# The attention weights of a fused attention, sampling, GRU and RK4 kernel are turned by a transposing DMA instead of TensorE

### Which function is being tuned?

```python
# x (64, 64, 512), cond (64, 512); 16 heads of 32
xn = rms_norm(x, g_norm) * (1.0 + scale) + shift          # scale, shift from cond
q, k, v = split_heads(xn @ W_qkv)                         # q, k normed per head
logits = einsum('bhqd,bhkd->bhqk', q, k) * d ** (-0.5)
attn = softmax(logits, axis=-1)                           # P, 64 x 64 for each batch and head
o = einsum('bhqk,bhkd->bhqd', attn, v)
x = x + o + o @ W_out
x = x + linear_sample(x, grid_from(cond))                 # gather of two taps along the last axis
x = x + gru(cond, x, W_ih, W_hh, b_ih, b_hh)              # 64 steps
x = x + rk4(cond, cond, x, coupling, bias)                # 64 steps
```

### What does the change do?

For pairs 0 to 29 TensorE no longer turns P. After GpSimd has normed P, ScalarE writes its high f16 half and GpSimd its low half into SBUF (halves, 128 x 2,048 f16, 512 KB). One transposing DMA on the SP queue turns both halves into PT at the start of the next slot. The mix of those pairs waits for that DMA. The last two pairs keep the old way. The tile halves takes the place where the split pieces of W_ih lay; these move into the room of two of the four staging buffers, so that weights are now staged in two buffers and loaded one slot ahead rather than two.

```diff
-    split = [front[:, 2 + u, :].bitcast(F16).rearrange("p (i n) -> p i n", i=2) for u in range(2)]
+    halves = front[:, 2:4, :].rearrange("p v n -> p (v n)").bitcast(F16).rearrange("p (i s k) -> p i s k", i=2, k=T)
...
-    stage = [room[k % 2][:, (2 + k // 2) * D:(3 + k // 2) * D] for k in range(4)]
+    stage, split32 = ([room[v][:, (2 + k) * D:(3 + k) * D] for k in range(2)] for v in range(2))
+    split = [a.bitcast(F16).rearrange("p (i n) -> p i n", i=2) for a in split32]
...
         def load_wr(k):
-            if k < 4:
+            if k < 2:
                 sp.wait_ge(cp_lo, KC)
                 sp.wait_ge(wo_lo, KC)
-            need(sp, wr_lo, k - 3)
-            sp.dma_start(stage[k % 4], wr_source(k)).then_inc(wr_in[k % 4], 16)
+            need(sp, wr_lo, k - 1)
+            sp.dma_start(stage[k % 2], wr_source(k)).then_inc(wr_in[k % 2], 16)
+
+        def turn_p(p):
+            sp.wait_ge(pl_done, p.n + 1)
+            need(sp, mix_done, p.n)
+            sp.dma_start_transpose(PT[:, :, :, :].rearrange("p i j n -> p (i j) n"), halves.rearrange("p i s k -> p (i s k)"))\
+                .then_inc(pt_in, 16)
...
         def slot(pair, i):
+            if p := pair(-2):
+                turn_p(p)
             if p := pair(3):
                 load_x(p)
...
-            if 0 <= i + 2 - WR_FROM < WR_PIECES:
-                load_wr(i + 2 - WR_FROM)
+            if 0 <= i + 1 - WR_FROM < WR_PIECES:
+                load_wr(i + 1 - WR_FROM)
...
+        def low_halves(p):
+            pool.wait_ge(ph_done, p.n + 1)
+            nc.gpsimd.tensor_tensor(halves[:, 1, :, :], S[:, :, :], halves[:, 0, :, :], ALU.subtract).then_inc(pl_done, 1)
...
             if p := pair(-1):
                 norm_p(p)
+                if p.n <= N2.n:
+                    low_halves(p)
...
+        def high_halves(p):
+            act.wait_ge(p_done, p.n + 1)
+            need(act, pt_in, p.n * 16)
+            a(halves[:, 0, :, :], S[:, :, :]).then_inc(ph_done, 1)
...
         def exps(p, lo, hi):
             act.wait_ge(mn_done, p.n + 1)
-            need(act, p_T, p.n)
+            need(act, pl_done, p.n)
...
-            if p := pair(-2):
-                high_p(p, 0)
-                high_p(p, 1)
...
             if 0 <= i - WR_FROM < WR_PIECES:
                 high_wr(i - WR_FROM)
+            if p := pair(-1):
+                high_halves(p)
...
-            if p := pair(-2):
-                low_p(p, 0)
-                low_p(p, 1)
...
         def turn_qk(p):
             pe.wait_ge(qn_done, p.n * 2 + 2)
-            need(pe, pt_ready, p.n - 1)
+            need(pe, qk_ready, p.n)
...
         def mix(p, b):
             if b == 0:
                 if p.n == 0:
                     pe.wait_ge(cp_lo, KC)
-                pe.wait_ge(pt_ready, p.n + 1)
+                if p.n <= N2.n:
+                    pe.wait_ge(pt_in, 16 * (p.n + 1))
+                else:
+                    pe.wait_ge(pt_ready, p.n - N2.n)
...
-                                  PT[rows_, k, h // 2, (r % 2) * T:(r % 2 + 1) * T], start=(t == 0), stop=(t == 2))
+                                  PT[rows_, k, r // 2 * KC + c, (r % 2) * T:(r % 2 + 1) * T], start=(t == 0), stop=(t == 2))
...
-            if p := pair(-2):
-                turn_p(p)
```

More of the change, by code:

```diff
@@ L234, in attention_and_sampling @@
         sem(n) for n in ("cp_in", "wo_in", "wo_plus", "wo_hi", "wo_lo", "cT_done", "cp_hi", "cp_lo", "wr_hi", "wr_lo"))
-    wr_in = [sem(f"wr_in{k}") for k in range(4)]
+    wr_in = [sem(f"wr_in{k}") for k in range(2)]
+    ph_done, pl_done, pt_in = sem("ph_done"), sem("pl_done"), sem("pt_in")
     wih_out = [sem(f"wih_out{u}") for u in range(2)]
@@ L507, in high_wr @@
         def high_wr(k):
-            act.wait_ge(wr_in[k % 4], 16 * (k // 4 + 1))
+            act.wait_ge(wr_in[k % 2], 16 * (k // 2 + 1))
             wr_free(act, k)
-            a(wr_piece(k, 0), stage[k % 4], scale=WS).then_inc(wr_hi, 1)
+            a(wr_piece(k, 0), stage[k % 2], scale=WS).then_inc(wr_hi, 1)
         def high_wv(k):
@@ L553, in high_v @@
             a(Vt[p.u][:, 0, :], psQ[:, 2, :]).then_inc(v_hi, 1)
+        def high_halves(p):
+            act.wait_ge(p_done, p.n + 1)
+            need(act, pt_in, p.n * 16)
+            a(halves[:, 0, :, :], S[:, :, :]).then_inc(ph_done, 1)
         def high_p(p, h):
-            act.wait_ge(p_T, p.n + 1)
+            act.wait_ge(p_T, p.n - N2.n)
             need(act, mix_done, p.n)
@@ L694, in _ @@
         squares_qk(N0, 1)
-        high_p(N2, 0)
         guess(NP + 1, QK)
-        high_p(N2, 1)
         high_v(N0)
@@ L745, in build @@
                     need(dve, samp_done, p.n * 2 + b - 1)
+                elif b == 1:
+                    for u in range(2):
+                        dve.wait_ge(wih_out[u], 3 * KC // 2 * 16)
                 if p.n == 0:
@@ L788, in low_p @@
         def low_p(p, h):
-            dve.wait_ge(pt_hi, p.n * 2 + h + 1)
+            dve.wait_ge(pt_hi, (p.n - N1.n) * 2 + h + 1)
             lo = v.tensor_tensor(PT[:, 1, 4 * h:4 * h + 4, :], psA[:, h, :].rearrange("p (j n) -> p j n", n=PART),
@@ L800, in subtract_least @@
             dve.wait_ge(mn_done, p.n + 1)
-            need(dve, p_T, p.n)
+            if p.n == N0.n:
+                dve.wait_ge(p_T, 1)
+            else:
+                need(dve, pl_done, p.n)
             v.tensor_tensor(S[:, :, :], psB[:, :, :].rearrange("p h (s k) -> p (h s) k", k=T),
@@ L852, in low_wr @@
             wr_free(dve, k)
-            v.scalar_tensor_tensor(out=wr_piece(k, 1), in0=stage[k % 4], scalar=WS, in1=wr_piece(k, 0),
+            v.scalar_tensor_tensor(out=wr_piece(k, 1), in0=stage[k % 2], scalar=WS, in1=wr_piece(k, 0),
                                    op0=ALU.mult, op1=ALU.subtract).then_inc(wr_lo, 1)
@@ L1033, in _ @@
         means(QK, N0, None)
-        low_p(N2, 0)
         newton(NP + 1, QK)
-        low_p(N2, 1)
         scale_qk(N0)
@@ L1082, in turn_qk @@
             pe.wait_ge(qn_done, p.n * 2 + 2)
-            need(pe, pt_ready, p.n - 1)
+            need(pe, qk_ready, p.n)
+            if p.n == 0:
+                pe.wait_ge(cond_kept, 1)
             for n in range(2):
@@ L1113, in turn_p @@
             pe.wait_ge(p_done, p.n + 1)
-            need(pe, qk_ready, min(p.n + 2, NP))
+            need(pe, qk_ready, NP)
+            if p.n == N0.n:
+                pe.wait_ge(pt_ready, 1)
             for j in range(HEADS // 2):
-                c, h = j // 2, j % 2
                 last = nc.tensor.transpose(psA[:, j // 4, j % 4 * PART:(j % 4 + 1) * PART],
-                                           S[:, h * 8 + 2 * c:h * 8 + 2 * c + 2, :].rearrange("p h k -> p (h k)"), ident[:, :])
+                                           S[:, 2 * j:2 * j + 2, :].rearrange("p h k -> p (h k)"), ident[:, :])
             last.then_inc(p_T, 1)
@@ L1281, in _ @@
         project(N0, 1)
-        turn_p(N2)
         project(N0, 2)
```

### What did one profiled run look like?

How to read it: one execution, slowest core, us unless ns; L and a number is a source line. 1 busy time by engine, 2 the same in 40 slices (tenths; PEclk the granted TensorE clock), 3 DMA queues, 4 the chain that set the end, 5 groups by cost and what they waited for, 6 DMA issues and landing times.

```text
span 1565.3 us, 95993 instructions
## 1 busy us (share of the span) xinstructions
PE 1511.4 (97%) x42395; PEld 1347.4 (86%) x42395; DVE 1360.1 (87%) x3317; ACT 943.3 (60%) x2884; POOL 688.2 (44%) x853
## 2 busy tenths in 40 slices
PE   5999999999999999899999999999999999999994
PEld 3577777777777777899999999999999999999994
DVE  7988888888888888589989899989998999899997
ACT  6677776777777764355555555555555555555553
POOL 2455555555555554434343434334343434334331
PEclk8999999999999999999999999999999999999998
DMA  6112221222222213000000000000000000000001
GB/s 226 40 58 58 63 58 56 62 65 70 73 70 77 63 33 111 23 11 15 13 14 15 15 14 12 16 15 14 13 13 15 15 14 12 15 15 15 13 13 16
DMA packets 106658, 59.87 MB, mean 38 GB/s; under 512 B 77369, under 2 KB 91873, under 8 KB 106241
## 3 DMA queue, kind: packets, MB, share of 16 engines
q1 hardware_dynamic: 106160, 53.71, 13.2%
q10 hardware_dynamic: 80, 0.02, 0.0%
HBM read 33.71 MB, written 11.60 MB: 29 GB/s over the span
## 4 chain that ended last, share of the span: by engine, by line
PE 92%; DVE 3%; issue 2%; ACT 0%; DMA 0%; SPq 0%; POOL 0%; POOLq 0%; DVEq 0%; ACTq 0%
PE psB L1390 34%; PE psA L1419 15%; PE psQ L1108 14%; PE psA L1424 7%; PE psQ L1149 7%; PE psO L1179 5%; PE psO L1167 2%; PE psA L1117 2%; PE psB L1131 2%; PE psA L1086 2%; PE psB L1188 1%; DMA vrows<-in_L_cond_g_k 0%; DVE Wx L837 0%; DVE room L751 0%; PE psQ L1204 0%
## 5 line engine op out<-in xcount | busy, mean ns | idle before, releaser
L1390 PE MATMUL psB<-first,Wx 128*128 128x64 f16 x9216 | 290.9, 193 | 3.3 <-issue 2.4
L1419 PE MATMUL psA<-ts,Cp 128*128 128x64 f16 x8192 | 283.0, 193 | 11.1 <-ACT ts L1458 10.8
L1390 PE MATMUL psB<-first,Whh 128*128 128x64 f16 x9072 | 286.4, 193 | 0.7
L1390 PEld LDWEIGHTS psB<-first,Wx 128*128 128x128 f16 x9216 | 278.2, 98 | 4.2 <-issue 3.9
L1390 PEld LDWEIGHTS psB<-first,Whh 128*128 128x128 f16 x9072 | 273.7, 98 | 1.5 <-issue 1.4
L1108 PE MATMUL psQ<-Wx,front 128*128 128x512 f16 x1152 | 267.4, 382 | 4.6 <-DVE front L914 3.9
L1458 ACT ACTIVATE ts<-qst 128x256 f16<-128x256 f32 x192 | 80.1, 417 | 314.5 <-DVE qst L1561 314.5
L1419 PEld LDWEIGHTS psA<-ts,Cp 128*128 128x128 f16 x8192 | 258.0, 98 | 12.5 <-ACT ts L1458 11.7
L1108 PEld LDWEIGHTS psQ<-Wx,front 128*128 128x128 f16 x1152 | 110.7, 98 | 122.3 <-DVE front L914 4.1
L1424 PE MATMUL psA<-ts,Cp 128*128 128x64 f16 x4096 | 162.4, 193 | 0.0
L1699 POOL TENSOR_TENSOR en<-rz,dn 128x256 f32<-128x256 f32 x64 | 46.7, 729 | 256.6 <-issue 255.8
(11 more groups left out here) (192 smaller groups left out, 3021.6 us busy)
## 6 DMA issues: line engine op xcount, KB each, us to landing
front<-in_x SPq DMA_DIRECT2D x32, 256.0 KB, 2.6
rows<-rows_dram SPq DMA_DIRECT2D x64, 128.0 KB, 2.9
out<-ot SPq DMA_DIRECT2D x512, 16.0 KB, 1.8
x<-x SPq DMA_DIRECT2D x29, 224.0 KB
Whh<-in_L_cond_W_qkv SPq DMA_DIRECT2D x12, 256.0 KB, 6.7
room<-in_L_cond_W_hh SPq DMA_DIRECT2D x12, 256.0 KB, 3.0
room<-in_L_cond_W_ih SPq DMA_DIRECT2D x12, 256.0 KB, 2.8
wih_dram<-front SPq DMA_DIRECT2D x12, 256.0 KB, 3.0
```

The lines of the kernel that those rows point to most:

```text
L1390: last = mm(o, W_[:, i, c, g * PART:(g + 1) * PART], src[:, j, c, :], start=False, stop=False, skip_group_check=True)
L1419: mm(psF[:, s % 2, m, :], Cp[:, i, c, m * PART:(m + 1) * PART], ts_[:, 0, c, :], start=(c == 0 and m == 0 and i == 0), stop=False, skip_gr ...
```

### What were the times without the change?

| what | value |
|---|---|
| median of 3 runs | 1569.72 us (1569.50 to 1570.03) |
| the profiled execution | 1567.16 us, span 1565.3 us |
| PE busy | 1511.4 us, 97% of the span |
| DVE busy | 1360.1 us, 87% |
| ACT busy | 943.3 us, 60% |
| POOL busy | 688.2 us, 44% |
| P's transposes on the chain that ended last (PE psA L1117) | 2% |

### What happened to the run time?

The kernel needs nearly the same time, 0.46% less.

| what | before | with the change |
|---|---|---|
| median, 17 runs each | 1570.03 us | 1562.37 us |
| lowest to highest | 1566.51 to 1576.93 us | 1557.18 to 1569.19 us |
| ratio (95% interval) | | 0.9954 (0.9940 to 0.9967) |
| the profiled execution, its span | 1567.16 us, 1565.3 us | 1563.63 us, 1561.8 us |
| PE, DVE busy | 1511.4, 1360.1 us | 1497.7, 1366.2 us |

The change is worth about 7 us, 0.5%, where 27 were forecast; the gain is small but clear of the noise. In the profiled executions the recurrences start at 635.31 us instead of 644.76, 9.5 us earlier. That the two profiled spans differ by only 3.5 us lies behind that point: from the first product with W_hh to the end the kernel before took 950.3 us and the changed one 956.3, with the same code there, and the six kernels of the experiments between 946.2 and 954.0.

What follows compares the result with a forecast made beforehand. The prediction took TensorE to bound the attention stage: 1569.7 us, less 30.6 for the transposes of 30 pairs, plus 4 for GpSimd's later modulate and x1's move, gave about 1543 us, range 1538 to 1596.

Steps and rivals of the forecast that it cites:

- TensorE bounds the stage, and its eight transposes of P leave it: Attention stage: TensorE's chain has no gap in an 18.61 us slot; removing 1.02 us of transposes gains at most 30.6 us.
- The other engines are not on the chain, so what they gain or lose there is worth nothing: Attention stage: ScalarE's and VectorE's copies of the halves out of PSUM go too, off TensorE's chain, worth nothing by themselves.
- GpSimd's modulate would start 0.5 us later: Attention slots: GpSimd's modulate starts some 0.5 us later, x1's move with it; a few microseconds may return, 4 summed.
- the move of x1: Attention slots: x1 moves with GpSimd's later modulate; the two together add 4 us to the forecast time.
- The transfer lands 4 to 5 us after its issue, within 5.3 us, and nothing waits: Before the mix: the 512 KB transfer, issued about 1.7 us into the slot, lands in 4 to 5 us; about 5.3 available.
- The strongest way to slower: Transfer before the mix: landing after 9 us costs 56 us against 30.6, about 1595 us; chance of slower 0.37.

### Why the prediction gave too high a gain

The main cause: the low half of P that GpSimd now computes (2.13 us in every slot) held back VectorE, which had hardly any time to spare, and VectorE then held back TensorE; at the start of the pipeline the same op also lay in the chain from P to the mix. With that one op left out for all pairs but the first, so that the result lacks these low halves, the changed kernel took 1545.07 us instead of 1562.37, ratio to the kernel before 0.9837 (0.9820 to 0.9853) instead of 0.9954, and nearly the whole forecast gain was there. A slot is one round of the pipeline, from one turning of q and k on TensorE to the next; 25 of them, from 110 to 564 us, are steady. In the profiled executions the last turning of q and k came 12.6 us earlier without the op: 8.2 us of it lie in the steady slots, 3.8 before them.

**TensorE bounds the stage, and its eight transposes of P leave it.** Right: in the undisturbed slots of the changed kernel TensorE needs 17.69 us instead of 18.61. That is 0.92 us a slot where 1.02 were taken: the chain of waits gives the piece from the end of the scores to the end of the transposes, and the next matmuls overlap that end (by start times, 315.36 to 316.29, it is 0.93). Over 30 pairs the most to be had was 27.6 us, not 30.6. A small miss.

**The other engines are not on the chain, so what they gain or lose there is worth nothing.** Here the prediction failed. It saw that VectorE loses two copies and that GpSimd's modulate would start 0.5 us later, priced the latter at a few microseconds (4 us with the move of x1), counted the new low half only as a delay of the transfer, and did not ask what VectorE runs while it runs. It runs a build, a part of the one-hot matrix for the sampling: an op with one tensor and one scalar operand, on f16 rows in SBUF. The first build of a slot took 0.34 us in every slot of the kernel before and up to 1.28 us against the new op; in a slot where it took 1.12 it ended 0.15 us after that op. The mean of all builds went from 538 to 663 ns, eight in a slot, so 1.0 us, and a small op on the means from 0.19 to 0.77, which together is more than the two copies of 0.69 us that VectorE saves. VectorE was 86% busy before in that stage and 89% after. In about every second slot it had no pause left: the scores waited for its low half of q and k (0.15 us more), and the output projection for its low half of the mixed values. Such slots took 18.3 to 19.0 us. The mean was 18.15 instead of 17.69, and 25 such slots make 11.4 us. The Trainium skill, in "SBUF — State Buffer", section "Who interferes with whom", says of a VectorE op in a two-port mode against GpSimd that "Whoever issues first gets the shared pair for the whole instruction; the other **fully blocks**", and counts tensor_scalar, the kind of op that a build is, among those that can run in such a mode; the trace agrees, in that GpSimd's op starts first (309.72 against 310.88 us) and the build ends with it.

What is shown and what is read: that the op is the cause in the steady slots is shown by two kernels whose mix did not depend on its transfer. With the op their mean slot was 18.12 us, without it 17.72, and the kernels took 1555.82 and 1546.72 us. With the transfers left out, or half their bytes, it stayed at 18.02 and 18.05 us. That the op acts through the builds is read from the traces. With the transfers left out, each of the 12 slots of 18.4 us had a first build of 1.20 us or more and each of the 13 slots of 17.7 us one of 0.34 or 0.35, and in a long slot VectorE worked for over 9 us without a pause up to the op that the output projection waited for. No wait of TensorE in the steady slots names GpSimd or ScalarE. The op on the means did no harm by itself: it took 1.01 us even where the mean slot was 17.72 us.

**The transfer lands 4 to 5 us after its issue, within 5.3 us, and nothing waits.** The size was right, 4.6 us in the middle, but some took up to 6.2 us. In 25 slots eight weight loads waited 7.4 us for it in all, and in four of these slots, the longest, the matmuls stood still for 3.7 us. Little of that is time lost, as VectorE's lateness makes the same slots long: with the mix made independent of its transfer the mean slot stayed at 18.12 us, and with half the bytes, where no mix waited, at 18.05. So the wait was worth about 0.1 us a slot. The strongest way to slower that the prediction named, a transfer of 9 us, did not occur.

**The start of the pipeline was left out.** The first pairs have no full TensorE list to hide behind, and the steps from P to the mix follow one another there. In the chain of the changed kernel in its third slot GpSimd's low half, the transfer and the mix stand end to end:

```profile
71.75 2.14 POOL front L427
73.91 5.71 DMA PT<-front
79.67 0.82 PE psO L1191 x48
```

The fourth turning of q and k started at 92.0 us instead of 87.0, though two sets of transposes were already gone. A mix that did not wait for its transfer brought this to 87.6 us, leaving out the low half to 88.2, and the first two pairs turned by TensorE to 86.2, though that kernel paid 3 us in the next slot; its ratio was 0.9929 (0.9913 to 0.9946) against 0.9954 (0.9940 to 0.9967).

The ledger at the stage's end: 4.1 us lost by 110 us, 11.6 gained in 25 slots, 2.0 in the rest, 9.5 in all; measured as a whole, 7. The rest of the kernel, whose code is the same, varied by up to 10 us between profiled executions.

It stays open why some slots with a transfer have gaps, up to 1.3 us, in which TensorE waited for nothing that the profile shows; the kernel without transfers did not have them. The mean of the slots was 18.02 us without the transfers and 18.12 with them, but the two kernels' times, 1556.5 and 1555.8 us, do not differ beyond their spread. No kernel left out VectorE's builds while GpSimd's op stayed, and none let another engine compute the low half.

### What carries over to other kernels?

When work is moved off the bounding engine, price what it becomes on the engines that take it by what runs beside it, slot by slot, and not by their idle share: GpSimd was busy for 55% of this stage, and yet one more op on it cost VectorE 1.0 us a slot in its builds alone. Find the engine with the next least slack and ask which of its ops will now meet the new one. And when two waits stand in one slot, remove them one at a time and look at the slot's length: only that tells which is the limit and which merely ends there. The total of a row of waits does not: the weight loads of the output projection waited 8.0 us in all for VectorE in the changed kernel and 7.5 us in one whose slots were all short; what differed was the longest wait, 0.9 against 0.4 us.

### What did the runs show of the hardware?

- A tensor_scalar op of VectorE (here a comparison), 128x512 in f16 from SBUF to SBUF, takes 0.34 us beside an idle GpSimd and up to 1.28 us when a GpSimd op of 2.13 us is under way, ending about as that op ends (at 312.00 against 311.85 us). A 128x33 tensor_scalar op was stretched in the same way, to 1.01 us from 0.19.
- A transposing DMA within SBUF of 128x2,048 f16 (512 KB) keeps the SP queue for 1.94 us and lands 4.6 us after its start (4.3 to 6.2). Half of it takes 1.29 us and lands in 3.1. The Trainium skill, in "VectorE: DVE Perf Modes", section "The three transpose paths", gives 1309 ns for one 128x128 block of bf16 by this path; the trace has no single block, but sixteen blocks of f16 in one transfer needed 4.6 us here, far less than sixteen times that.
- The transfers took the DMA engines' busy share from 0.22 to 0.39 (110 to 561 us). With no transfers at all the mean slot was 18.02 us against 18.12, so they took little from the compute engines. This fits the rule of "SBUF — State Buffer" in the Trainium skill, section "Who interferes with whom", that DMA has ports of its own.
